# A third bank for the maxima, rounded late products, weight parts on GpSimd, and a new order of steps

### What does this kernel compute?

```
x  = L0_attn_x                                   # [8, 512, 128]
xn = layernorm(x)
s  = ssm(xn)     # in_proj, causal conv of 4 taps, softplus gate, scan 0.9/0.1, out_proj, + res
g  = silu(encoder_layer(xn))   # attention, 16 heads of 8; layernorm; 8 experts, top 1, ReLU; layernorm
x  = x + s * g
xn = layernorm(x)
s  = linear_attention(xn)      # relu(q), relu(k), v; 4 heads of 32; projection and bias
g  = silu(moe(xn))             # 15 experts, top 3, GELU gate, plus a shared expert of width 256
x  = x + s * g
```

### What does the change do?

- The maxima products rotate over three PSUM banks instead of two. The banks of the shifts and turned outputs are now those of the general uses (`ps_b`, `ps_a`), and `ps_c` is the weighted sums' bank, used late.
- The first layer's experts rotate over two other pairs of banks; all ReLUs are on ScalarE.
- The late query, key and value products are made from rounded parts and rests (three products for one). Rounding and rests of `w_qkv1`, `fc1` and `sfc1` are made on GpSimd; before, rests were made on VectorE and rounded parts on ScalarE.
- The fill products are gone (their step lies behind the end), and every table of steps is new; maxima, scores and the parts of a unit have step lists of their own.

```diff
-LAG = 16
-EARLY = 4
-RELU_ON_VECTOR = [0, 1]
-PARTS_HI = [66, 79, 96, 102, 105, 106, 110, 113, 125]
-PARTS_LO = [78, 79, 82, 85, 96, 101, 117, 133, 135]
-FFN1 = [184, 217]
-UNIT_DOWN = 5
-UNIT_ADD = 6
-END = 270
-FILL = [6, 12, 8, 8, 13, 18, 11, 13, 6, 19]
+FFN1 = {"up": [245, 246, ...], "gelu": [226, 227, ...], "mul": [204, 205, ...], "down": [249, 250, ...], "add": [208, 210, ...]}
+END = 331
+FILL = [334, 334, ...]
+MAXIMA = [3, 4, 5, 7, 8, 11, ..., 148, 151, 153]
+SCORES = [26, 29, 30, 37, 38, 41, ..., 198, 199, 202]
+POOL_AT = {..., "rstd1_0": 40, "residual0": 44, "rstd1_1": 53, "residual1": 54, "rstd2_0": 55, ...,
+           "qkv1_parts": 52, "shared_parts": 25, "parts0": 37, "parts1": 45, "parts2": 46, "parts3": 47, "parts4": 48,
+           "parts5": 49, "parts6": 50, "parts7": 51}
...
-        ps_m, ps_t = bank[0:2], bank[2:4]
-        ps_o, ps_a, ps_b, ps_c = bank[4:8]
+        ps_m, ps_t = bank[0:3], bank[3:5]
+        ps_o, ps_a, ps_b = bank[5:8]
+        ps_c = ps_o
+        ps_up, ps_down = (ps_a, bank[1]), (ps_b, bank[0])
...
-                if i >= 2:
-                    pe.wait_ge(s_read, i - 1)
+                if i >= 3:
+                    pe.wait_ge(s_read, i - 2)
...
-                pe.matmul(ps_m[i % 2][:], q, k, start=True, stop=True).then_inc(s_made, 1)
+                pe.matmul(ps_m[i % 3][:], q, k, start=True, stop=True).then_inc(s_made, 1)
...
-                    pe.matmul(ps_b[:, 0:SH], w_qkv1[:, 0:P], xT1[:, h, :], start=True, stop=True).then_inc(gb.made, 1)
+                    pe.wait_ge(qkv1_split, 2)
+                    pe.matmul(ps_b[:, 0:SH], qkv1_hi(0, P), xT1_hi[:, h, :], start=True, stop=False)
+                    pe.matmul(ps_b[:, 0:SH], qkv1_hi(0, P), xT1_lo[:, h, :], start=False, stop=False)
+                    pe.matmul(ps_b[:, 0:SH], w_qkv1_lo[:, 0:P], xT1_hi[:, h, :], start=False, stop=True).then_inc(gb.made, 1)
...
+            def qkv1_parts():
+
+                pool.wait_ge(t_made, ITEMS * NI)
+                pool.wait_ge(w_lin1, 16 * 4)
+                p.tensor_copy(qkv1_hi(0, 3 * P), w_qkv1[:]).then_inc(qkv1_split, 1)
+                pool.wait_ge(qkv1_split, 1)
+                p.tensor_tensor(w_qkv1_lo[:], w_qkv1[:], qkv1_hi(0, 3 * P).bitcast(F32), ALU.subtract).then_inc(qkv1_split, 1)
+
+            def fc1_parts(i):
+
+                pool.wait_ge(w_ffn1, 16 * 4)
+                if i < 4:
+                    pool.wait_ge(s_made, ITEMS * NI)
+                else:
+                    pool.wait_ge(t_made, ITEMS * NI)
+                p.tensor_copy(fc1_pair_hi(i), fc1_pair(fc1, i)).then_inc(fc1_rounded, 1)
+                pool.wait_ge(fc1_rounded, i + 2)
+                p.tensor_tensor(fc1_pair(fc1_lo, i), fc1_pair(fc1, i), fc1_pair_hi(i).bitcast(F32), ALU.subtract).then_inc(fc1_split, 1)
```

More of the change, by code:

```diff
@@ L64 @@
[L64 to L68, removed]
@@ L80 @@
[L80 to L85, removed]
@@ L86 @@
-FFN1 = [184, 217]
+SHIFT = [19, 39, 67, 74, 97, 128, 152, 170]
+SHIFTED = [19, 44, 65, 71, 100, 123, 149, 158]
+WEIGHTED = [[34, 42, 50, 53], [71, 72, 73, 81], [90, 91, 126, 127], [134, 135, 136, 137], [141, 142, 161, 162], [168,
+            169, 175, 178], [183, 184, 189, 193], [196, 203, 204, 205]]
+OUTPUT = [50, 81, 124, 135, 161, 178, 193, 203]
+TURN = [56, 84, 133, 147, 173, 182, 200, 207]
+WRITTEN = [70, 80, 124, 147, 159, 162, 165, 168]
+AT = {"k1": 2, "k1_hi": 3, "k1_sum": 334, "q1": 6, "q1_hi": 4, "q1_sum": 334, "k2": 10, "k2_hi": 7, "k2_sum": 14,
[3 rows of a table added]
+      "z1_gate": 122, "p": 155, "p_end": 157, "scan": 154, "res": 165, "res_sum": 156, "s_turn": 191, "s_tok": 191,
+      "u0": 9, "u1": 14, "v": 1, "u0_sb": 6, "u1_sb": 10, "v_sb": 1, "k1_whole": 2, "q1_whole": 5, "q0": 0, "q0_hi":
+      0, "q0_sum": 0}
@@ new lines @@
+POST_AT = [{"onT": 156, "on_sb": 155, "proj": 158, "r1": 155, "z": 157, "turn2": 174, "x1": 173, "logits": 179,
+           "group": 161, "gexp": 182, "expert": 163, "eexp": 189, "comb": 164, "cturn": 197, "cT": 196, "bias": 201,
+           "bias_add": 166, "x1_lo": 160}, {"onT": 209, "on_sb": 204, "proj": 212, "r1": 170, "z": 173, "turn2": 219,
+           "x1": 209, "logits": 222, "group": 177, "gexp": 212, "expert": 178, "eexp": 213, "comb": 179, "cturn": 228,
+           "cT": 216, "bias": 230, "bias_add": 183, "x1_lo": 176}]
@@ new lines @@
+UP = [[187, 195, 210, 211, 213, 214, 220, 221], [223, 224, 227, 229, 233, 235, 238, 239]]
+HIDDEN = [[187, 195, 205, 206, 207, 208, 210, 211], [214, 215, 217, 219, 220, 221, 222, 224]]
+DOWN = [[206, 208, 215, 216, 217, 218, 225, 226], [231, 232, 234, 236, 237, 241, 242, 244]]
+SUM = [[167, 169, 171, 172, 174, 175, 180, 181], [186, 187, 190, 192, 193, 196, 197, 200]]
+TAIL_AT = [{"stats2": 182, "z2": 184, "gain": 185, "tanh": 218, "w": 188, "ws": 189, "stats3": 191, "xn1": 194,
[3 rows of a table added]
+GATE1_AT = [{"lsum": 199, "score": 201, "top8": 203, "rep": 207, "mask": 209, "tsum": 215, "comb": 218, "cturn1": 259,
+            "cT1": 237, "bias1": 262, "bias1_sb": 227}, {"lsum": 258, "score": 260, "top8": 261, "rep": 262, "mask":
+            263, "tsum": 265, "comb": 266, "cturn1": 298, "cT1": 290, "bias1": 302, "bias1_sb": 274}]
@@ new lines @@
+LIN_AT = [{"q": 270, "q_sb": 240, "kv": 248, "kv_sb": 229}, {"q": 281, "q_sb": 250, "kv": 291, "kv_sb": 287}]
+LIN2_AT = [{"vk": 297, "vk_sb": 269, "num": 301, "on": 273, "oT": 307, "oT_sb": 293, "pr": 313, "s1": 285}, {"vk":
+           334, "vk_sb": 334, "num": 306, "on": 278, "oT": 315, "oT_sb": 297, "pr": 318, "s1": 291}]
+FFN1 = {"up": [245, 246, 247, 251, 253, 254, 256, 257, 258, 260, 264, 266, 268, 271, 273, 275, 277, 283, 285, 287,
+        289, 294, 296, 299, 305, 308, 309, 311, 316, 319, 320, 322, 324, 326], "gelu": [226, 227, 228, 230, 231, 233,
+        234, 235, 236, 238, 239, 240, 241, 242, 243, 244, 246, 247, 248, 249, 250, 288, 289, 291, 292, 294, 295, 296,
+        298, 299, 300, 301, 302, 303], "mul": [204, 205, 206, 212, 214, 217, 219, 223, 225, 228, 231, 233, 236, 238,
+        242, 244, 247, 249, 252, 254, 257, 264, 267, 271, 277, 279, 281, 283, 288, 290, 293, 294, 296, 299], "down":
+        [249, 250, 252, 255, 261, 263, 265, 267, 269, 272, 274, 278, 279, 282, 284, 286, 288, 290, 292, 293, 295, 300,
+        303, 304, 310, 312, 314, 317, 321, 323, 325, 327, 328, 329], "add": [208, 210, 220, 222, 224, 226, 229, 232,
+        235, 237, 239, 243, 246, 248, 251, 253, 255, 256, 259, 268, 270, 272, 275, 276, 280, 282, 284, 287, 292, 295,
+        297, 298, 300, 301]}
@@ new lines @@
+MAXIMA = [3, 4, 5, 7, 8, 11, 12, 13, 16, 18, 21, 22, 23, 25, 27, 28, 31, 33, 35, 36, 40, 43, 45, 47, 49, 52, 54, 57,
+          58, 59, 62, 64, 66, 69, 77, 78, 79, 85, 86, 88, 94, 95, 96, 99, 102, 103, 104, 110, 111, 112, 114, 117, 118,
+          120, 121, 125, 129, 130, 140, 145, 146, 148, 151, 153]
+SCORES = [26, 29, 30, 37, 38, 41, 46, 48, 55, 60, 61, 63, 65, 68, 70, 75, 76, 80, 82, 83, 87, 89, 92, 93, 98, 100,
+          105, 106, 108, 109, 115, 116, 122, 123, 131, 132, 138, 139, 143, 144, 149, 150, 154, 159, 160, 163, 164,
+          166, 167, 171, 172, 176, 177, 180, 181, 185, 186, 188, 190, 192, 194, 198, 199, 202]
@@ L105, with __init__ @@
+W1_HI = [133, 134, 156, 157]
+POOL_AT = {"heads0": 1, "heads1": 4, "heads2": 6, "shifted0": 7, "heads3": 12, "shifted1": 14, "shifted2": 19,
[8 rows of a table added]
+POOL_END = 331
 class Uses:
-    def __init__(self, made, read, names):
+    def __init__(self, made, read, uses):
         self.made, self.read = made, read
-        self.at = {n: i for i, n in enumerate(names)}
+        self.at = {n: i for i, (_, n) in enumerate(uses)}
+        self.steps = [s for s, _ in uses]
     def start(self, name):
@@ L116, in full, with before @@
         return self.at[name] + 1
+    def before(self, step):
+        return sum(s < step for s in self.steps)
 class Steps:
@@ L127, in after, with in_order, ga_uses, odd_uses @@
         return self.at[name] + 1
[L130 to L134, removed]
+def in_order(at):
+    return [(s, n) for s, _, n in sorted((s, i, n) for i, (s, n) in enumerate(at))]
+def ga_uses():
+    at = [(-2, "xT_0"), (-1, "k0")] + [(AT[n], n) for n in ("k1", "k2", "k3", "z0", "z1", "p", "res", "s_turn")]
+    at += [(TURN[n], f"ot{n}") for n in range(NI)]
+    return in_order(at + [(UP[h][e], f"up{h * E0 + e}") for h in range(H) for e in range(0, E0, 2)])
+def odd_uses(steps, name):
+    return in_order([(steps[h][e], f"{name}{h * E0 + e}") for h in range(H) for e in range(1, E0, 2)])
+def gb_uses():
+    at = [(-1, "xT_1")] + [(AT[n], n) for n in ("q0", "q1", "q2", "q3")]
+    at.append((AT["bo"], "bo"))
+    at += [(SHIFT[n], f"shift{n}") for n in range(NI)]
+    for h in range(H):
+        at += [(POST_AT[h][n], f"{n}_{h}") for n in ("onT", "proj", "turn2", "logits", "cturn", "bias")]
+    at += [(DOWN[h][e], f"y{h * E0 + e}") for h in range(H) for e in range(0, E0, 2)]
+    for h in range(H):
+        at += [(LIN_AT[h]["q"], f"lq_{h}"), (LIN_AT[h]["kv"], f"lkv_{h}")]
```

(184 more changed lines are left out.)

161 lines of the change are left out of this document (80 added, 81 removed), and 26 rows, old and new, of tables (AT, POOL_AT, TAIL_AT).

### What does the profiler show before the change?

How to read it: one execution, slowest core, us unless ns; L and a number is a source line. 1 busy time by engine, 2 the same in 40 slices (tenths; PEclk the granted TensorE clock), 3 DMA queues, 4 the chain that set the end, 5 groups by cost and what they waited for, 6 DMA issues and landing times.

```text
span 172.3 us, 3591 instructions; the slowest of 8 cores (170.4 to 172.3 us)
## 1 busy us (share of the span) xinstructions
PE 163.9 (95%) x1172; PEld 128.7 (75%) x1172; DVE 138.5 (80%) x407; ACT 99.6 (58%) x210; POOL 77.2 (45%) x98
## 2 busy tenths in 40 slices
PE   7999998999999999999999988999999999999980
PEld 6865676455645556546779987998899999999960
DVE  2366879887779789877548898879997999989984
ACT  2168757875576658787797746484544334343420
POOL 8365798998959997667000342200120380000000
PEclk9999889999999999999999999999999999999998
DMA  5899995000000000000000000000000000000100
GB/s 113 227 329 306 319 326 212 0 6 0 4 0 0 0 4 0 0 4 0 2 4 0 2 0 4 0 0 0 4 2 0 0 4 0 0 8 0 34 0 30
DMA packets 4320, 8.37 MB, mean 49 GB/s; under 512 B 823, under 2 KB 3406, under 8 KB 3918
## 3 DMA queue, kind: packets, MB, share of 16 engines
q1 hardware_dynamic: 3742, 7.89, 14.8%
q10 hardware_dynamic: 560, 0.25, 0.5%
HBM read 7.88 MB, written 0.26 MB: 47 GB/s over the span
## 4 chain that ended last, share of the span: by engine, by line
PE 79%; DVE 13%; issue 3%; POOL 2%; ACT 0%; DVEq 0%; POOLq 0%
PE bank L510 10%; PE bank L522 9%; PE bank L492 9%; PE bank L734 7%; PE bank L620 4%; PE bank L453 4%; PE bank L458 4%; PE bank L719 4%; PE bank L721 4%; PE bank L720 4%; PE bank L462 3%; PE bank L469 3%; DVE acc L1172 2%; DVE acc L1318 2%; POOL rstd L1420 2%
## 5 line engine op out<-in xcount | busy, mean ns | idle before, releaser
L1053 DVE TENSOR_REDUCE nm<-bank 128x1 f32<-128x512 f32 x64 | 42.0, 686 | 8.3 <-PE bank L492 8.1
L844 ACT ACTIVATE probs<-bank 128x512 f32<-128x512 f32 x44 | 25.1, 598 | 10.4 <-PE bank L510 10.3
L939 ACT ACTIVATE gel<-bank,vec 128x256 f32<-128x256 f32 x34 | 16.2, 475 | 25.4 <-PE bank L721 24.6
L510 PE MATMUL bank<-qx,ks 128*128 128x512 f32 x64 | 29.6, 475 | 0.0
L492 PE MATMUL bank<-ks,qm 128*128 128x512 f32 x64 | 28.9, 462 | 0.5 <-DVE nm L1053 0.5
L1418 POOL TENSOR_SCALAR rstd<-mv 128x2 f32<-128x2 f32 x6 | 1.4, 232 | 40.4 <-DVE mv L1029 40.4
L734 PE MATMUL bank<-fc,a 128*128 128x128 f32 x120 | 18.6, 278 | 0.8 <-DVE acc L1318 0.5
L1318 DVE SCALAR_TENSOR_TENSOR acc<-bank,comb_all,acc 128x128 f32<-128x128 f32 x60 | 18.1, 343 | 0.3 <-PE bank L734 0.2
L620 PE MATMUL bank<-w,hz 128*128 128x128 f32 x128 | 17.2, 279 | 0.3 <-ACT hz L897 0.3
L1300 DVE SCALAR_TENSOR_TENSOR a<-bank,vec,gel 128x256 f32<-128x256 f32 x34 | 16.3, 479 | 1.4 <-issue 1.2
L492 PEld LDWEIGHTS bank<-ks,qm 128*128 128x128 f32 x64 | 12.4, 194 | 6.5 <-DVE nm L1053 1.9
(11 more groups left out here) (244 smaller groups left out, 390.9 us busy)
## 6 DMA issues: line engine op xcount, KB each, us to landing
w<-in_w SPq DMA_DIRECT2D x2, 1024.0 KB, 10.0
fc<-in_fc SPq DMA_DIRECT2D x1, 1920.0 KB, 16.4
fc<-in_fc SPq DMA_DIRECT2D x1, 960.0 KB, 18.9
rows<-in_rows SPq DMA_DIRECT2D x1, 512.0 KB
w_dt<-in_w_dt SPq DMA_DIRECT2D x1, 256.0 KB, 4.7
sfc<-in_sfc SPq DMA_DIRECT2D x1, 256.0 KB, 10.4
out<-x_all SPq DMA_DIRECT2D x2, 128.0 KB, 2.0
w_in<-in_w_in SPq DMA_DIRECT2D x1, 192.0 KB, 4.4
```

What stands on the lines that cost most here:

```text
L510: pe.matmul(ps_t[j % 2][:], ks[:, g, kt * P:(kt + 1) * P], qx[:, n % 2, 2 * rp:2 * rp + 2, :], start=True, stop=True).then_inc(t_made, 1)
L844: a.activation(prob(j), ps_t[j % 2][:], ACT.Exp, scale=SCALE).then_inc(exp_done, 1)
L939: a.activation(gel[:, k % RING, :], ps_g[k % RING][:, 0:SH], ACT.Gelu, bias=bias).then_inc(gelu_done, 1)
L1053: v.tensor_reduce(nm[:, n % 2, t, r:r + 1], ps_m[i % 2][:], AX, ALU.max, negate=True).then_inc(s_read, 1)
```

### What were the times without the change?

| what | value |
| --- | --- |
| time, median of 3 | 173.21 us (lowest 172.69) |
| profiled execution, span | 172.3 us |
| spans of the eight cores | 170.4 to 172.3 us |
| TensorE products busy | 163.9 us, 95% |
| TensorE weight loads busy | 128.7 us, 75% |
| VectorE busy | 138.5 us, 80% |
| ScalarE busy | 99.6 us, 58% |
| GpSimd busy | 77.2 us, 45% |
| chain that ended last | TensorE 79%, VectorE 13%, issue 3%, GpSimd 2% |

### What was expected?

Two limits were taken to meet: VectorE, with TensorE close behind, in the second expert layer, and VectorE's maxima in the attention. 173.2 - 4 - 1.5 - 0.5 = 167.2 us, plus 0.8 us given back: 168.0 us, range 162 to 174.

### Did it help?

Run time went down by 0.83%.

| what | before | after |
| --- | --- | --- |
| time, median | 172.99 us | 171.36 us |
| ratio of times, 95% interval | 1 | 0.9917 (0.9897 to 0.9936) |
| profiled execution, span | 172.3 us | 170.0 us |
| TensorE products busy | 163.9 us | 160.4 us |
| VectorE busy | 138.5 us | 133.8 us |

The account below looks back on a forecast made before the run.

Parts of the forecast that it names:

- half of VectorE's 7.8 us of relief comes off the end, 4 us: Nearly all after 75 us: rests and ReLU halves leave VectorE, 7.8 us; about half, 4 us, gained, TensorE being close behind.
- The third bank: Attention: TensorE runs a product ahead of the maxima, ending perhaps a third of 8.1 us of waits; counted 1.5 us.
- The fills: Ten fill products, about 0.5 us each, go; they stood mostly where TensorE would have waited, so 0.5 us gained.
- The late query, key and value products: These late products on TensorE shrink by well under 1 us; not counted in the sum.
- The strongest way to be slower: GpSimd's late parts, ahead of the second half's reciprocal roots, hold its experts some 8 us: 177 us; slower by over 2%: 0.16.

### Why the prediction missed by its largest term

The prediction was 168.0 us, 5.2 us faster; the time was 171.36 us, 1.4 us faster in the ratio of 0.9917. The direction was right, the size was not, and one step carries the error.

- **The step that failed: half of VectorE's 7.8 us of relief comes off the end, 4 us.** The relief is nine rests of weights (what rounding leaves over, 6.1 us) and four halves of ReLUs (1.7 us). It came to nothing in the kernel as changed. From the last score product to the end it took 85.1 us before and 85.0 us after, with TensorE at 74.0 us of its own work both times (its products at the spacing they have without a wait) and 6.6 and 6.4 us of gaps between them. Leaving the nine rests (6.1 us of VectorE) out of the kernel before, with nothing put on GpSimd, gained 0.8 us (ratio 0.9953, 0.9919 to 0.9987). The prediction argued from the stretch of 110 to 130 us, where VectorE was busy for 17.75 of 20 us, but none of the work taken away lay there: it lay from 79.9 to 101.8 us, and from 75 to 102 us VectorE was busy for 19.87 of 27 us beside a TensorE that was busy for 26.57. What VectorE does less in such a stretch is mostly idle time more. The question to ask was which gaps of TensorE end on a rest, and there were few gaps to close, 6.6 us in 80.
- **The relief itself was smaller than counted.** VectorE's busy time fell by 4.7 us (138.5 to 133.8), not by 7.8. Of the missing 3.1 us, about 2.8 are three operations of 8 columns in the first half's gate, which take 1.06 to 1.14 us beside GpSimd's new rests and 0.17 us elsewhere.
- **What took the relief's place.** Putting the rests back on VectorE in the kernel after cost 2.7 us (ratio 1.0073). So the relief does hold the new order up, but that order needs it: without it the late part takes 87.4 us, 2.3 us more than the old order's 85.1 with the same rests on the same engine. In the new order the second half's projection is added 3.8 us earlier (90.5 for 94.3 us), but the second half's first down product comes 2.3 us later (104.9 for 102.6 us), since more of the first half's experts are still to be done: in the slowest core's trace the down products of two of their eight experts have started when the projection is added, and those of five had in the kernel before. The lead is down to 1.0 us at the last down product of the layer. All ReLUs are now on ScalarE, and ScalarE's share of the chain of waits went from 0 to 4%. How much of the 2.3 us is the order, how much the ReLUs and how much my places for the rests was not told apart.
- **TensorE is close to the limit there, not the limit alone.** With 3.8 us of its products left out of the kernel after, in the first layer's experts, the time was only 0.7 us less (0.9878 against 0.9917), and its gaps grew by 2.5 us, with ReLUs on ScalarE and steps of VectorE on the chain of waits. So a second limit lies close beneath TensorE in the new order. Which of these steps makes it was not tested apart.
- **The third bank, a third of 8.1 us of waits, 1.5 us.** The size fits, the cause isn't shown: the maxima's waits fell from 8.1 to 4.9 us, the last maxima product starts 8.7 us earlier (63.7 for 72.4 us), and the last score product 1.4 us earlier (84.1 for 85.5 us). This 1.4 us is the measured gain: the main cause of the outcome is that the attention ends 1.4 us sooner, and the rest of the kernel is as long as it was. About 0.9 us of it are waits of TensorE that closed (the fills' time counted as waits), and about 0.5 us are products that moved behind the last score. How much of the 0.9 us the bank made is not known, so that the term came out near is partly luck. Bank and order can't be parted: with the new order held to two maxima products at a time, as with two banks, the kernel lost 11.6 us (ratio 1.0585), nearly all before the last score.
- **The fills, 0.5 us.** Nothing: with the ten fills alone left out the kernel before kept its time (1.0008, 0.9986 to 1.0029), and 4.3 us of products became 4.4 us of gaps.
- **The late query, key and value products, not counted as well under 1 us.** They shrank by about 0.5 us of TensorE (12 records at 0.216 us, then 18 at 0.118 us), as large as the term given to the fills. It doesn't show behind the last score, where TensorE's own work is 74.0 us in both kernels, because as much of other products moved there; without that the part behind the last score would be about 0.5 us longer.
- **The strongest way to be slower: GpSimd's late parts hold the second half's root for 8 us, 177 us in all.** They did stand before it, but the root began only 1.4 us after its input (94.04 for 92.62 us), and TensorE had other experts to do. With the root and the residual put first, which would have cured that, the kernel was 5.1 us slower than the kernel after (ratio 1.021 to the kernel before): the parts then ran beside VectorE's second gate, where operations of 8 columns went from 0.17 us to as much as 1.12. The prediction priced the moved work by GpSimd's own time and not by what it does to VectorE, the cost that the kernel as changed mostly avoids by where the parts lie.

### What carries over to other kernels?

Before crediting an engine's relief, find the stretch in which the work taken away lies, and take the busy times from there and not from a fuller stretch further on. Then count the idle time of the fullest engine in that stretch and what ends each piece of it. A run with the work simply left out tells what it is worth in the old order; in a new order it can be worth more (here 0.8 and 2.7 us). Work moved to GpSimd has to be placed as well as paid for: beside VectorE's one-input operations and those that read a bank it didn't lengthen them here, beside a chain of small ones with two SBUF inputs it multiplied their time. A new order and a new resource (a bank) have to be tested together and apart, as an order made for three can be ruined by two though an older one lives with two.

### What did the runs show of the hardware?

**GpSimd's rests hold up VectorE's operations with two inputs in SBUF.** In the kernel after itself, the first half's gate runs beside the first late parts. From VectorE's timeline:

```profile
77.69 0.16 DVE L1197 TENSOR_REDUCE gm<-g 128x2 f32<-128x8 f32 x1 [0.29 <-ACT g L962]
77.88 1.06 DVE L1199 SCALAR_TENSOR_TENSOR g<-g,rows 128x8 f32<-128x8 f32 x1
78.97 0.16 DVE L1202 TENSOR_REDUCE gm<-g 128x2 f32<-128x8 f32 x1
...
79.73 1.14 DVE L1206 SCALAR_TENSOR_TENSOR g<-g 128x8 f32<-128x8 f32 x1
...
81.70 1.10 DVE L1214 TENSOR_TENSOR g<-g 128x8 f32<-128x8 f32 x1
```

The same operation on the second half, with GpSimd idle, takes 166 ns. Three of them add some 2.8 us. The gate's last operation starts at 82.1 us as in the kernel before, though its first started 2.0 us sooner (75.3 for 77.2 us, medians over the cores). With the nine rests back on VectorE, and only the rounding left to GpSimd, it starts at 80.7 us with the first at 75.2 us. Here it costs little: the last score came only 0.2 us sooner in that kernel. The Trainium skill, "SBUF — State Buffer", section "Who interferes with whom", says that VectorE and GpSimd contend only for a shared pair of ports, which is an exclusive lock, and that a VectorE instruction with two SBUF inputs contends with a GpSimd instruction that reads SBUF. The trace agrees: the small operations end with GpSimd's rest (101.04 and 101.02 us with the root put first), and the one-input reductions beside it keep their 0.16 us. VectorE's sums of the experts, whose one operand is in a bank, take 0.61 us for two beside GpSimd's rests at 88.0 and 89.1 us, as they do elsewhere.

**The same waits cost two cores of eight their clock.** With the root put first, TensorE was busy for some 2.7 to 2.9 of the 4 us from 100 to 104 us on all eight cores, at a granted clock of 1.00. On two of them the clock was 0.77 and 0.69 from 104 to 108 us and 0.50, the lower of the two levels (1.2 GHz), from 108 to 112 us, and it was back at 1.00 from 116 us. The other six were busy for 2.6 to 2.8 us from 104 to 108 us too and stayed at 1.00. The two ended at 174.5 and 173.9 us, the six at 171.3 to 172.3 us, and the kernel's time is that of the slowest core. So a wait that nearly every core gets away with can still cost the kernel about 2 us more than itself.
